# Order of the first loads in an eight-core graph kernel: pair 1's x and adjacency ahead of W1's transpose

## The edit

In SyncE's program the issue of `w1t` (258 KB) moves behind the issues of pair 1's x and adjacency (128 KB each). The number of loads, their sizes and the queue are the same, and no other engine's program is touched.

```diff
             load_x(0)
             load_adj(0)
-            load_weights("w1t")
             load_x(1)
             load_adj(1)
+            load_weights("w1t")
             load_weights("w1")
             load_x(2)
             load_adj(2)
```

## The computation

```python
h = jnp.maximum(_layernorm(x, axis=-1), 0.0)
neighbor_sum = jnp.einsum('bnm,bmd->bnd', adjacency, x)     # x is h here
agg = epsilon * x + neighbor_sum
h = jnp.einsum('bnd,dh->bnh', agg, W1) + b1                 # W1: 128 x 512
h = jax.nn.silu(_rmsnorm(h, rms_weight))
out = jnp.einsum('bnh,hd->bnd', h, W2) + b2
...
```

## Where the time went without the edit

| | |
|---|---|
| median of 3 runs | 83.63 us (83.56 to 83.65) |
| profiled execution: its own time | 84.05 us |
| its span, slowest core (core 0) | 82.3 us |
| spans of cores 1 to 7 | 80.8, 80.8, 81.3, 81.3, 81.4, 81.0, 81.1 us |
| granted TensorE clock, core 0 | 1.000 |
| busy on core 0 | PE 89%, VectorE 66%, ScalarE 54%, GpSimd 26% |
| main queue | 2880 packets, 4.39 MB, 19.0% of 16 engines' span |
| chain that ended last | PE 70%, issue 9%, POOL 7%, DVE 6%, DMA 3%, ACT 2% |

### Profiler output for the unedited kernel

The page is one execution under the profiler, slowest core; times in us unless marked ns, Lnnn a source line. Parts: engine busy times, 40 slices in busy tenths (PEclk is TensorE's granted clock), DMA queues, the critical chain, the costliest instruction groups (busy, mean ns, idle before and its releaser), DMA issues.

```text
span 82.3 us, 1564 instructions; the slowest of 8 cores (80.8 to 82.3 us)
## 1 busy us (share of the span) xinstructions
PE 73.0 (89%) x484; PEld 65.7 (80%) x484; DVE 54.7 (66%) x165; ACT 44.3 (54%) x88; POOL 21.4 (26%) x39
## 2 busy tenths in 40 slices
PE   2999998939999999999999499999999999999800
PEld 2789695819889848999999399999999988788700
DVE  4846996586999999989752346508037309766980
ACT  4231152779598377999919969920201153633710
POOL 3086596298300671000450070000000060000000
PEclk9999999999999999999999999999999999999999
DMA  0987965891000000000000000000000000000033
GB/s 10 154 242 174 336 188 78 311 363 44 0 0 0 0 0 0 4 0 0 8 0 0 4 0 0 8 0 0 0 0 0 4 8 0 0 0 0 0 127 128
DMA packets 3032, 4.50 MB, mean 55 GB/s; under 512 B 464, under 2 KB 2000, under 8 KB 3024
## 3 DMA queue, kind: packets, MB, share of 16 engines
q1 hardware_dynamic: 2880, 4.39, 19.0%
q10 hardware_dynamic: 144, 0.01, 0.1%
HBM read 3.88 MB, written 0.52 MB: 54 GB/s over the span
## 4 chain that ended last, share of the span: by engine, by line
PE 70%; issue 9%; POOL 7%; DVE 6%; DMA 3%; ACT 2%; DVEq 0%; POOLq 0%
PE bank L325 13%; PE bank L326 13%; PE bank L329 13%; PE bank L400 9%; PE bank L391 7%; DMA x_in<-x_nodes 3%; PE bank L453 2%; PE bank L438 2%; PE bank L445 2%; POOL rms L1240 2%; POOL rstd L1227 2%; PE bank L408 2%; POOL adj_eps L1250 2%; PE bank L370 1%; DVE stats L950 1%
## 5 line engine op out<-in xcount | busy, mean ns | idle before, releaser
L325 PE MATMUL bank<-c_hi,w_hi 128*128 128x248 f32 (+3 forms) x52 | 15.4, 296 | 0.0
L326 PE MATMUL bank<-c_hi,w_lo 128*128 128x248 f32 (+3 forms) x52 | 14.8, 284 | 0.0
L329 PE MATMUL bank<-c_lo,w_hi 128*128 128x248 f32 (+3 forms) x52 | 14.8, 284 | 0.0
L1227 POOL TENSOR_TENSOR rstd<-var,minus_half 128x2 f32<-128x2 f32 x8 | 6.0, 748 | 19.2 <-DVE var L957 16.2
L325 PEld LDWEIGHTS bank<-c_hi,w_hi 128*128 128x128 f32 x52 | 9.8, 189 | 0.1
L326 PEld LDWEIGHTS bank<-c_hi,w_lo 128*128 128x128 f32 x52 | 9.8, 189 | 0.1
L337 PE MATMUL bank<-warm_x,warm_w 128*128 128x512 f32 (+1 forms) x23 | 8.5, 504 | 1.6 <-DVE warm_w L1110 1.6
L329 PEld LDWEIGHTS bank<-c_lo,w_hi 128*128 128x128 f32 x52 | 9.8, 189 | 0.0
L391 PE MATMUL bank<-agg,w_raw 128*128 128x256 f32 x32 | 8.5, 384 | 0.1
L742 ACT ACTIVATE v<-v,vec 128x256 f32<-128x256 f32 x16 | 7.6, 507 | 1.6 <-DVE v L989 1.6
L400 PE MATMUL bank<-w_raw,v 128*128 128x128 f32 x64 | 8.4, 275 | 0.0
(11 more groups left out here) (125 smaller groups left out, 164.7 us busy)
## 6 DMA issues: line engine op xcount, KB each, us to landing
w_raw<-weights SPq DMA_DIRECT2D x2, 544.0 KB, 11.3
w_raw<-weights SPq DMA_DIRECT2D x2, 384.0 KB, 9.3
x_in<-x_nodes SPq DMA_DIRECT2D x4, 128.0 KB, 5.0
adj_in<-adj_t SPq DMA_DIRECT2D x4, 128.0 KB, 4.9
w_raw<-weights SPq DMA_DIRECT2D x2, 256.0 KB, 5.5
w_raw<-weights SPq DMA_DIRECT2D x1, 258.0 KB, 4.7
out<-tanh_z SPq DMA_DIRECT2D x1, 256.0 KB, 2.1
out<-tanh_z SPq DMA_DIRECT2D x2, 128.0 KB, 1.8
```

Of the source, the lines that this page charges most:

```text
L325: nc.tensor.matmul(out_ps, part(w_hi, name, block_), hi, start=first, stop=False)
L326: nc.tensor.matmul(out_ps, part(w_lo, name, block_), hi, start=False, stop=False)
L329: return nc.tensor.matmul(out_ps, part(w_hi, name, block_), lo, start=False, stop=last)
L1227: nc.gpsimd.tensor_tensor(rstd[:, a], var[:, a], minus_half[:], ALU.pow).then_inc(rstd_ready, 1)
```

## A guess before measuring

Core 0, the slowest, was taken to set the time, through GpSimd's b2 wait; +0.5 us gram product, +0.3 copy, -0.3 b2 wait made about 0, plus 0.05 for runs with early b2: 83.68 us, range 83.3 to 84.15.

## Measured

The edit cost 0.84% of the run time.

The changed kernel took 84.56 us (median of 8 runs, 84.05 to 85.91) beside 83.65 us (83.56 to 84.16) for the kernel before in the same sitting. The ratio of the two kernels is 1.0084, 95% interval 1.0053 to 1.0115: slower by about 0.8%, 0.7 us. The median lies above the forecast range (83.3 to 84.15).

What follows compares the result with a forecast made beforehand.

Steps and rivals of the forecast that it cites:

- That the change removes no work and gains nothing: Loads in the first 10 us: same bytes, same queue; GpSimd gets pair 1's adjacency 0.4 us earlier, gain nil.
- How late the transpose comes: W1's transpose on core 0: lands at about 7.16 us, so the gram product starts near 7.4, about 0.5 us later.
- The copy of the aggregation: VectorE taking pair 0's aggregation result: about 0.3 us later on core 0, 0.7 us on core 6.
- What idle time does to TensorE: TensorE's wait before the gram product: counted only as delay, about 0.5 us, with no term for the clock.
- its rule for the landing: W1's transpose, last of three loads, lands when pair 1's adjacency landed before: about 7.16 us on core 0.
- That a later wait takes up the slip: GpSimd's 1.41 us wait for b2 on core 0 shrinks by 0.3 us, absorbing the copy's 0.3 us delay.
- strongest counter-case: b2 at GpSimd lands earlier in timed runs than in the trace, nothing absorbs the delay: 83.95 us.

## Afterwards

### Why the prediction was wrong

**The measured loss and its cause.** The changed kernel is slower by 0.84% (0.53% to 1.15%), and in a second sitting by 0.89% (0.54% to 1.24%). With the changed load order, W1's transpose lands after TensorE has run out of work, TensorE idles for 0.7 to 1.8 us, and on some of the eight cores the next products run at half clock. On core 5 the granted clock was 0.54 from 8 to 10 us and 0.61 from 10 to 12, the gram product took 1.86 us instead of 1.16, the aggregation 1.06 instead of 0.61, and that core ended at 82.2 us. Only the slowest core counts, so one core of eight is enough: every run of the changed kernel in the first sitting had a core with a mean clock of 0.98 or less, and 7 of 10 in the second. In the first sitting (6 runs) those cores took 82.75 us in the median, the others 81.40; the kernel before had no such core in 47 runs. Five more warm-up products in the gap, with a gram product as late as in the changed kernel, brought the loss down to 0.22% (-0.04% to 0.48%) and left no such core. What is left would be the later gram product itself; its interval reaches zero. The half clock without the lateness also cost less than the loss: with the three warm-up products ahead of the gram product taken out of the kernel before, the gram product was slow on six of eight cores but on time, and the kernel took 0.26% more (-0.1% to 0.63%). So the loss came from the two together, a late gram product that also runs at half clock.

The Trainium skill, TensorE: Matmul & The Clock Gate, section "What's actually happening", says that a gate halves the array's clock according to how busy it has lately been. This case's trace agrees on core 5: 0.18 us of work between 6 and 8 us, then a granted clock of 0.54. The work in that stretch does not decide it alone: core 3 of the same execution did 0.43 us and kept its clock, and a core that had done 0.46 us in the kernel with only a wait added fell to 0.52.

**That the change removes no work and gains nothing** was right. GpSimd got pair 1's adjacency at most 1.5 us earlier (core 6: 6.61 instead of 8.08), and VectorE still reached the statistics of pair 1 behind its small vectors.

**How late the transpose comes** was undersized. The prediction took the landing of the last of the three loads, 7.16 us, for that of the transpose once it is last, and a gram product 0.5 us later. On core 0 it started at 8.01 instead of 6.88, 1.1 us later; over the eight cores the shift was 0.4 to 2.3 us, the largest being core 1's (8.27 instead of 5.97). A second execution of the changed kernel had 7.38 to 8.14. The copy of the aggregation slipped by 0.6 us on core 0, not 0.3.

**What idle time does to TensorE** was left out, and this is the step that failed. The prediction reckoned the wait as time on a chain, product after product at its old duration; on core 5 the gram product and the aggregation took 1.86 and 1.06 us, not 1.16 and 0.61. Even with its rule for the landing, the moment at which pair 1's adjacency is there, it would have been wrong: in the kernel before, with the gram product held back until then (it started at 6.5 to 8.4 us) and no load moved, the loss was 0.75% (0.45% to 1.04%), with a core of lowered clock as the slowest in 6 of 9 runs.

**That a later wait takes up the slip** was wrong. GpSimd adds the bias b2 to x before it takes an inverse root that TensorE needs, and the prediction let the slip vanish in the 1.41 us for which GpSimd waited for b2's load on core 0, the slowest core of one execution. In the changed kernel's trace core 0 has no wait there at all (cores 1 and 7 waited 0.56 and 0.51 us, the other five not):

```profile
15.16 0.19 POOL L1230 TENSOR_TENSOR shift<-minus_mean,rstd 128x2 f32<-128x2 f32 x1
15.31 0.73 POOL L1256 TENSOR_TENSOR x_b<-x_in,b_sb 128x256 f32<-128x256 f32 x1
```

Over 47 runs of the kernel before, core 0 was the slowest in 5. Its late b2 belongs to that one execution and is not what bounds the kernel in general; even there the next-longest wait for b2 was 0.33 us (core 2). The prediction's own strongest counter-case, nothing takes up the slip, gave 83.95 us: nearer, but without the clock, and 0.6 us short of the median of 84.56 us.

**What stays open.** Which core is hit differs from run to run, and the length of the wait does not settle it. In one execution cores 1, 3, 4 and 7 idled 1.66 to 1.73 us and kept their clock, core 5 idled 1.82 and lost it. One core (7) of the changed kernel's profiled execution was slow for another reason, a late lot of convolution weights (1.28 us of waiting); another (core 7 of the second sitting's, 82.0 us) had its gram product at full rate too. Neither was isolated, but three kernels with the same load order are level with or within half a per cent of before, so the loads do not make the difference. How the 0.22% that stays with the gap filled divides between delay and chance can't be said.

### What to carry to other kernels

When a change makes TensorE wait, look at what it did before the wait and price the products after it at both clock levels; then look at all cores, for the slowest of eight decides. A wait that a load causes can be made harmless by putting work that is ready ahead of it in the engine's order: with pair 0's aggregation ahead of the gram product the same load order cost nothing (ratio 0.9992, 0.997 to 1.0014). Do not let a forecast rest on one wait of the slowest core of one execution; see whether the other cores have it.

### What the runs showed of the hardware

TensorE waits of 1.54, 1.82 and 2.12 us were followed by granted clocks of 0.51 to 0.64 for about 4 us; waits of 1.66 to 1.73 us on four other cores were not. A core whose clock has not yet risen can stay low: with the first three warm-up products slow (1.63 us) and 0.61 us of waiting, the gram product took 2.09 us. But this is chance too; a core with the same warm-up products and a longer wait ran it at full rate (core 6 of the changed kernel, first sitting):

```profile
5.46 1.63 PE L337 MATMUL bank<-warm_x,warm_w 128*128 128x512 f32 x3
...
7.78 1.16 PE L351 MATMUL bank<-w_raw 128*128 128x129 f32 x8 [0.69 <-DMA w_raw<-weights]
```

The granted-clock column does not show that first slow phase: it reads 1.00 for 8 to 10 us on the core whose gram product took 2.09 us instead of 1.16, so the duration of a known product is the surer sign early in a kernel. Loads do not simply change places: with the same sizes, the product that waits for the transpose started 0.4 to 2.3 us later, not by the same time on every core. On the three cores that waited for the transpose both before and after, the start moved by 0.44, 1.29 and 1.93 us.
